# A one-core transformer block: slot numbers spread through DRAM instead of a table turned on TensorE, and a new order at the end

### What is the reference?

```python
x = x + tanh(g_xattn) * xattn(ctx, ctx, layernorm(x), Wk, Wv, bv, Wq, bq, Wo, bo)
x = x + tanh(g_ffn) * ffn(layernorm(x), router_w, ...)

def ffn(x, router_w, expert_bias, shared_w1, shared_w2, shared_w3, routed_w1, routed_w2, routed_w3):
    shared_out = (silu(x @ shared_w1) * (x @ shared_w2)) @ shared_w3     # hidden 512
    scores = sigmoid(x @ router_w)
    _, top_idx = top_k(scores + expert_bias, 2)
    gates = sum(one_hot(top_idx) * take_along_axis(scores, top_idx)[..., None], axis=-2)
    for w1, w2, w3, g in experts:                                        # 16 experts, hidden 128
        routed_out += (silu(x @ w1) * (x @ w2)) @ w3 * g[:, None]
    return shared_out + routed_out
```

### Which lines change?

The slot numbers are cast to bf16 on GpSimd, written to DRAM by a DMA, and read back by a second DMA as one row of 1,024 on each of 96 partitions; VectorE compares each row with the slot number of its partition, which gives `slot_hotT` itself. `turn_slots`, `copy_slots`, `slot_hot_bf` and `ident_bf` go. ScalarE issues three of the six expert loads. At the end, `pick_up` and what follows it move ahead by one chunk's work; one gated output goes through ScalarE (`scaled`) and GpSimd (an add) instead of VectorE; the splitting of `y_parts` is shared out over VectorE, ScalarE and GpSimd; and the last adds are reordered.

```diff
@@ SyncE @@
-                listed_expert[0:1, :], engines=[mybir.EngineType.SP], min_val=0, max_val=E - 1,
+                listed_expert[0:1, 0:DENSE + 1], engines=[mybir.EngineType.SP], min_val=0, max_val=E - 1,
...
-            for i in (0, *range(DENSE, LISTED), *range(1, DENSE)):
+            for i in (0, DENSE, 1):
                 load_expert(i, listed[i])
+            sp.wait_ge(slot_bf_ready, 1)
+            sp.dma_start(slots_dram.rearrange("(p b) -> p b", b=B), slot_bf[:, :]).then_inc(slots_written, 16)
+            sp.wait_ge(slots_written, 16)
+            sp.dma_start(slot_rows[:, :, :].rearrange("p s b -> p (s b)"), slots_dram[None, :].to_broadcast([ROWS, P * B])).then_inc(slots_read, 16)
@@ GpSimd @@
+            pool.tensor_tensor(slot_of_row[:, :], slot_ident[:, :], slot_number[:, :], ALU.mult).then_inc(slot_of_row_ready, 1)
...
-            pool.wait_ge(slot_hot_ready, 1)
-            for t in range(2):
-                pool.tensor_copy(slot_hot_bf[:, 4 * t:4 * t + 4, :, :],
-                                 slot_hot[:, 4 * t:4 * t + 4, None, :].to_broadcast([P, 4, PARTS, SLOTS])).then_inc(slot_hot_bf_ready, 1)
+            pool.wait_ge(slot_ready, 1)
+            pool.tensor_copy(slot_bf[:, :], slot[:, :]).then_inc(slot_bf_ready, 1)
             pool.wait_ge(y_rest_ready, 1)
             pool.tensor_copy(y_parts[SLOTS:2 * SLOTS, :], y_rest[SLOTS:2 * SLOTS, :]).then_inc(y_middle_ready, 1)
+            pool.wait_ge(y_second_ready, 1)
+            pool.tensor_tensor(y_parts[2 * SLOTS:ROWS, :], y_rest[2 * SLOTS:ROWS, :], y_second[2 * SLOTS:ROWS, :], ALU.subtract)\
+                .then_inc(y_last_ready, 1)
+            pool.wait_ge(sum_added, 2)
+            pool.wait_ge(scaled_ready, 1)
+            pool.tensor_tensor(acc[:, 4:6, :], acc[:, 4:6, :], scaled[:, :, :], ALU.add).then_inc(third_added, 1)
@@ ScalarE @@
-            for k in range(9, SHARED):
+            for k in range(9, 13):
                 silu(k)
+            act.wait_ge(listed_expert_ready, 1)
+            _, listed = nc.values_load_multi_w_load_instructions(
+                listed_expert[0:1, DENSE + 1:LISTED], engines=[mybir.EngineType.Activation], min_val=0, max_val=E - 1,
+                skip_runtime_bounds_check_because="four bits")
+            for k in range(13, SHARED):
+                i = DENSE + 1 + k - 13
+                act.dma_start(tile_w[:, i, :], routed_w[bass.ds(listed[k - 13], 1), :, :].rearrange("e p f -> (e p) f")).then_inc(w_loaded[i], 16)
+                silu(k)
...
-            copy_slots(0)
             silu(FIRST)
-            copy_slots(1)
...
+            nc.scalar.copy(y_second[2 * SLOTS:ROWS, :], y_rest[2 * SLOTS:ROWS, :]).then_inc(y_second_ready, 1)
+            silu(FIRST + 3)
+            silu(SECOND)
+            act.wait_ge(dense_gate_ready, 1)
+            act.wait_ge(down_done, FIRST + 3)
+            for i in range(2):
+                last = nc.scalar.mul(scaled[:, i, :], bank[Y_BANK[2]][:, i * D:(i + 1) * D], dense_gate[:, 4 + i:5 + i])
+            last.then_inc(scaled_ready, 1)
@@ VectorE @@
+            def spread_slots(t):
+                dve.wait_ge(slots_read, 16)
+                half = slice(t * P // 2, (t + 1) * P // 2)
+                nc.vector.tensor_scalar(slot_hotT[:, :, half].rearrange("p b s -> p s b"), slot_rows[:, half, :], slot_column[0:ROWS, 0:1], None,
+                                        ALU.is_equal).then_inc(slot_hotT_ready, 1)
...
             moments_x2(3)
+            dve.wait_ge(slot_of_row_ready, 1)
+            nc.vector.reduce_sum(slot_column[:, :], slot_of_row[:, :], AX).then_inc(slot_column_ready, 1)
...
             join_picked()
+            count_pairs()
             share(FIRST)
-            count_pairs()
+            spread_slots(0)
+            hide_picked()
+            spread_slots(1)
+            copy_pick_hid()
             share(FIRST + 1)
-            hide_picked()
             add_first(0)
-            copy_pick_hid()
             share(FIRST + 2)
             add_first(1)
+            part_picked()
             share(FIRST + 3)
-            part_picked()
-            add_first(2)
             share(SECOND)
-            add_first(3)
-            share(SECOND + 1)
             add_summed(0)
             add_summed(1)
+            share(SECOND + 1)
+            add_first(3)
             share(SECOND + 2)
             add_second(0)
+            add_second(1)
             share_last()
-            for g in range(1, G):
-                add_second(g)
+            add_second(2)
+            add_second(3)
@@ TensorE @@
             def dense_down(n, g):
                 k = (FIRST, SECOND)[n] + g
                 pe.wait_ge(hid_ready, k + 1)
-                if FIRST + 2 <= k < SECOND + 2:
+                if k == SECOND:
+                    pe.wait_ge(scaled_ready, 1)
+                elif k == SECOND + 1:
+                    pe.wait_ge(acc_ready, 6)
+                elif k in (FIRST + 2, FIRST + 3):
                     pe.wait_ge(acc_ready, 2 * (k - FIRST - 1))
...
             turn_picked()
-            turn_slots(0)
             dense_up(0, 0)
-            turn_slots(1)
+            pick_up()
             share_down(15)
             dense_up(0, 1)
-            pick_up()
-            pe.wait_ge(slot_hotT_ready, 2)
+            turn_pick_hid()
             dense_down(0, 0)
+            pick_down()
             dense_up(0, 2)
-            turn_pick_hid()
             dense_down(0, 1)
-            pick_down()
+            sum_picked()
             dense_up(0, 3)
-            sum_picked()
+            dense_up(1, 0)
             dense_down(0, 2)
-            dense_up(1, 0)
+            return_picked()
+            dense_up(1, 1)
             dense_down(0, 3)
-            dense_up(1, 1)
-            return_picked()
             dense_up(1, 2)
             dense_down(1, 0)
+            dense_down(1, 1)
             up_last()
-            dense_down(1, 1)
             dense_down(1, 2)
             dense_down(1, 3)
```

More of the change, by code:

```diff
@@ L58, in flamingo_block @@
     PICK_BANK = 2
-    TURN_BANK = (0, 5)
+    slots_dram = nc.dram_tensor("slots_dram", [P * B], BF16, kind="Internal").ap()
     with ExitStack() as stack:
@@ L90, in flamingo_block @@
         before = sb("before", [P, P], BF16)
-        ident_bf = sb("ident_bf", [P, P], BF16)
         slot_number = sb("slot_number", [P, SLOTS])
@@ L147, in flamingo_block @@
         slot_hot = sb("slot_hot", [P, B, SLOTS])
-        slot_hot_bf = sb("slot_hot_bf", [P, B, PARTS, SLOTS], BF16)
+        slot_bf = sb("slot_bf", [P, B], BF16)
+        slot_rows = sb("slot_rows", [ROWS, P, B], BF16)
+        slot_of_row = sb("slot_of_row", [P, SLOTS])
+        slot_column = sb("slot_column", [P, 1])
         key_total = sb("key_total", [P, 8], I32)
@@ L176, in flamingo_block @@
         acc = sb("acc", [P, B, D])
+        scaled = sb("scaled", [P, 2, D])
         final = sb("final", [P, B, D])
@@ L251, in flamingo_block @@
         slot_hot_ready = sem("slot_hot_ready")
-        slot_hot_bf_ready = sem("slot_hot_bf_ready")
+        slot_bf_ready = sem("slot_bf_ready")
+        slots_written = sem("slots_written")
+        slots_read = sem("slots_read")
+        slot_of_row_ready = sem("slot_of_row_ready")
+        slot_column_ready = sem("slot_column_ready")
         picked_done = sem("picked_done")
@@ L271, in flamingo_block @@
         y_last_ready = sem("y_last_ready")
-        slot_hot_turned = sem("slot_hot_turned")
         slot_hotT_ready = sem("slot_hotT_ready")
@@ L281, in flamingo_block @@
         sum_added = sem("sum_added")
+        dense_gate_ready = sem("dense_gate_ready")
+        scaled_ready = sem("scaled_ready")
+        third_added = sem("third_added")
         final_ready = [sem(f"final_ready{g}") for g in range(G)]
@@ L406, in _ @@
                                base=0, pattern=[[1, P]], channel_multiplier=-1).then_inc(pick_consts_ready, 1)
-            pool.tensor_copy(ident_bf[:, :], ident[:, :]).then_inc(pick_consts_ready, 1)
             pool.iota(slot_number[:, :], pattern=[[1, SLOTS]], base=1, channel_multiplier=0,
@@ L411, in _ @@
             for i in range(2, STRIPS):
-                pool.wait_ge(pick_consts_ready, 2 + i)
+                pool.wait_ge(pick_consts_ready, 1 + i)
                 pool.tensor_tensor(slot_ident[:, :], slot_ident[:, :], ident[:, i * SLOTS:(i + 1) * SLOTS], ALU.add)\
                     .then_inc(pick_consts_ready, 1)
-            pool.wait_ge(pick_consts_ready, 2 + STRIPS)
+            pool.wait_ge(pick_consts_ready, 1 + STRIPS)
+            pool.tensor_tensor(slot_of_row[:, :], slot_ident[:, :], slot_number[:, :], ALU.mult).then_inc(slot_of_row_ready, 1)
             pool.tensor_copy(slot_sum[:, :, :], slot_ident[:, None, :].to_broadcast([P, PARTS, SLOTS])).then_inc(slot_sum_ready, 1)
@@ L418, in _ @@
             pool.memset(over_weight[:, DENSE:8], 0.0).then_inc(pick_consts_ready, 1)
-            pool.wait_ge(pick_consts_ready, 4 + STRIPS)
```

(43 more changed lines are left out.)

### What does the profiler show before the change?

One profiled execution on the slowest core, in us unless ns is written; L12 is line 12 of the kernel. 1 busy time (PEld: TensorE's weight loads), 2 busy tenths in 40 slices (PEclk: granted clock), 3 DMA queues, 4 the chain that ended last, 5 costly groups with the idle time before them and its releaser, 6 DMA issues.

```text
span 57.8 us, 1236 instructions
## 1 busy us (share of the span) xinstructions
PE 53.3 (92%) x368; PEld 45.0 (78%) x368; DVE 39.3 (68%) x169; ACT 24.5 (42%) x74; POOL 22.2 (38%) x53
## 2 busy tenths in 40 slices
PE   4998799999999999999999999999999999999800
PEld 1346599977989999998499999897896879899700
DVE  0009999999893979432259989692655765989940
ACT  0442667886899541325532312224454213224100
POOL 4403159998975979990020065342000001000000
PEclk9999999999999999999999999999999999999999
DMA  0599974000000000000000000328850000000253
GB/s 0 123 318 276 311 316 166 0 0 0 0 17 0 0 0 0 0 0 0 6 0 0 0 0 0 58 95 274 196 210 0 0 0 0 0 0 17 69 179 115
DMA packets 4695, 3.97 MB, mean 69 GB/s; under 512 B 336, under 2 KB 4560, under 8 KB 4688
## 3 DMA queue, kind: packets, MB, share of 16 engines
q1 hardware_dynamic: 4112, 3.47, 19.9%
q10 hardware_dynamic: 576, 0.41, 2.9%
HBM read 3.36 MB, written 0.52 MB: 67 GB/s over the span
## 4 chain that ended last, share of the span: by engine, by line
PE 71%; DVE 17%; DMA 6%; issue 1%; DVEq 0%
PE bank L972 18%; PE bank L973 17%; PE bank L986 13%; PE bank L1013 7%; DMA x_sb<-in_x_dram 6%; DVE stats L599 4%; DVE xn L615 4%; PE bank L944 2%; DVE mean_var L603 2%; DVE var_eps L606 2%; PE bank L950 2%; PE bank L924 1%; PE bank L937 1%; PE bank L1031 1%; DVE final L787 1%
## 5 line engine op out<-in xcount | busy, mean ns | idle before, releaser
L503 ACT ACTIVATE silu_t<-bank 128x256 f32<-128x256 f32 x23 | 8.9, 385 | 18.3 <-PE bank L973 17.4
L752 DVE TENSOR_TENSOR hid<-silu_t,bank 128x256 f32<-128x256 f32 x23 | 9.5, 418 | 8.6 <-ACT silu_t L503 5.5
L986 PEld LDWEIGHTS bank<-shared_sb,hid 128*128 128x128 f32 x64 | 9.2, 191 | 1.3 <-issue 0.4
L986 PE MATMUL bank<-shared_sb,hid 128*128 128x128 f32 x64 | 10.1, 281 | 0.0
L972 PE MATMUL bank<-x2nT,shared_sb 128*128 128x256 f32 x32 | 9.6, 383 | 0.0
L973 PE MATMUL bank<-x2nT,shared_sb 128*128 128x256 f32 x32 | 9.5, 379 | 0.0
L973 PEld LDWEIGHTS bank<-x2nT,shared_sb 128*128 128x128 f32 x32 | 6.1, 190 | 0.8
L972 PEld LDWEIGHTS bank<-x2nT,shared_sb 128*128 128x128 f32 x32 | 4.8, 191 | 0.1
L381 POOL TENSOR_SCALAR x2g<-x,mean_var,rstd 128x128 f32<-128x128 f32 x6 | 4.8, 799 | 0.3
L599 DVE BATCH_NORM_STATS2 stats<-x_sb 128x6 f32<-128x128 f32 x8 | 1.9, 282 | 4.2 <-DMA x_sb<-in_x_dram 4.2
L366 POOL TENSOR_TENSOR rstd<-var_eps,neg_half 128x2 f32<-128x2 f32 x4 | 2.8, 703 | 5.1 <-DVE var_eps L606 4.9
(11 more groups left out here) (158 smaller groups left out, 104.6 us busy)
## 6 DMA issues: line engine op xcount, KB each, us to landing
tile_w<-in_routed_w_dram SPq DMA_DIRECT2D x6, 192.0 KB, 3.3
shared_sb<-in_shared_w_dram SPq DMA_DIRECT2D x1, 768.0 KB, 6.5
out_dram<-final SPq DMA_DIRECT2D x3, 128.0 KB, 1.8
x_sb<-in_x_dram SPq DMA_DIRECT2D x2, 128.0 KB, 3.8
ctx_sb<-in_ctx_dram SPq DMA_DIRECT2D x2, 128.0 KB, 3.8
x_sb<-in_x_dram SPq DMA_DIRECT2D x1, 256.0 KB, 4.5
ctx_sb<-in_ctx_dram SPq DMA_DIRECT2D x1, 256.0 KB, 4.7
params<-in_attn_params_dram ACTq DMA_DIRECT2D x1, 201.0 KB, 3.1
```

The source lines that it names most:

```text
L503: nc.scalar.activation(silu_t[:, k % 3, :], bank[UP_BANK[k % 3]][:, 0:256], ACT.Silu).then_inc(silu_ready, 1)
L752: nc.vector.tensor_tensor(hid[:, k % 3, :], silu_t[:, k % 3, :], bank[UP_BANK[k % 3]][:, 256:512], ALU.mult)\
L986: last = nc.tensor.matmul(dst[:, c * P:(c + 1) * P], hid[:, k % 3, i * P:(i + 1) * P], w3s[:, j, :], start=(j == 0 and c == 0), stop=(j == ...
```

### What were the times without the change?

| measure | value |
|---|---|
| time, median of 3 runs | 59.67 us (59.48 to 61.22) |
| the profiled execution | 59.55 us, span 57.8 us |
| busy: TensorE, weight load | 53.3 us (92%), 45.0 us (78%) |
| busy: VectorE, ScalarE, GpSimd | 39.3, 24.5, 22.2 us |
| chain that ended last, by engine | PE 71%, DVE 17%, DMA 6% |
| granted TensorE clock | 9 tenths or more in every slice |

### What was expected?

TensorE's list after 40.86 us and the adds behind its last matmul were taken to bound the kernel. Some 0.75 us gained, mostly eaten by round-trip waits, moved the end by -0.4 to +0.5 us: 59.4 us, within 58.7 to 60.6 us.

### Faster or slower?

The edit cost 9.3% of the run time.

The changed kernel took 65.28 us (median of 4 runs, 64.82 to 65.98), the kernel before 60.45 us (median of 4 runs, 59.48 to 61.77); the ratio is 1.093 with a 95% interval of 1.082 to 1.105. Slower by 9%, where 59.4 us was forecast, and outside the range of 58.7 to 60.6 us. The span went from 57.8 to 63.1 us.

The account below looks back on a forecast made before the run.

Parts of the forecast that it names:

- The mechanism: TensorE at `turn_pick_hid` waits for the rows, the first comparison and `hide_picked`, as VectorE's list puts the comparison ahead.
- no matmul of the turned table remains on the chain: TensorE's list after 40.86 us: eight turning matmuls removed, 0.22 + 0.22 = 0.44 us on the chain.
- the price of that hold-up: TensorE's wait at `turn_pick_hid`: 0.3 to 1.1 us, and some 0.3 us more behind the second comparison.
- The write: Slot numbers to DRAM, issued at about 38.4 us among expert loads: 2.2 to 2.8 us.
- no other wait binds: In the new end, no wait other than those for the rows and comparisons was to bind.
- The comparison: VectorE's first comparison of the returned rows, ahead of `hide_picked`: about 0.6 us.
- The gain: End of the kernel: some 0.75 us gained where nothing stalls, before the round trip's waits are set against it.
- The 0.6 us of stalls: TensorE between 40.9 and 53.4 us: short stalls the new order could win back, at best 0.6 us.
- The end behind the last up matmuls: Behind the last `hid`, four adds instead of six: about 0.5 us less.
- The way to the slower side that was named: Both transfers contend with expert loads at 3.3 us median each: rows near 45.2 us, kernel about 61.2 us.

### Why was the prediction wrong?

**The main cause.** The changed kernel is 9% slower because its slot numbers return from DRAM 7.7 us after they are computed (38.2 to 45.9 us in the trace after), and VectorE's list has the first comparison, which needs them, ahead of the work that TensorE needs next. TensorE stood still for 2.2 us there and soon after ran 3.4 us at a granted clock of 0.52. Three runs show it. With the old turned table put back and all else of the change kept, the kernel took 60.07 us, 1.004 times the kernel before. With the round trip kept but both comparisons moved behind the work that TensorE waits for, it took 61.56 us instead of 65.28 us. With other numbers sent through DRAM long before, so that the same comparisons never wait, the stretch from the slot numbers to the last add was 18.22 us, against 22.90 us as changed and 17.76 us with the old table.

**The sum.** In that stretch, the 22.90 - 17.76 = 5.14 us that the round trip and the comparisons cost more than the turned table divide so: the comparisons, in place of the turning matmuls, 18.22 - 17.76 = 0.46 us; the wait for the rows and its consequences 22.90 - 18.22 = 4.68 us, of which the slow clock about 1.5 us (from the start of `pick_down` to the end of the chain, 11.99 us as changed and 10.49 us with the wait filled by matmuls on constants), which leaves 3.2 us for the wait itself. The parts interact and each comes from one trace, so these shares are of that order and not exact.

**What held.** The mechanism was forecast: the comparison in VectorE's list holds up `turn_pick_hid` on TensorE. That no matmul of the turned table remains on the chain is right, and so is its size, 0.44 us. The step that failed is the price of that hold-up. The forecast had TensorE wait 0.3 to 1.1 us and some 0.3 us more behind the second comparison; it waited 2.2 and 0.6 us, and then lost about 1.5 us to its clock, which the sum had at nothing. Against it stood a gain that did not come.

**The write (forecast 2.2 to 2.8 us, measured 4.42 us).** This is the largest term that was wrong. The forecast set it between a lone store of 1.7 us and the loads' landings of 2.4 to 3.8 us, as if 2 KB could only be faster than 192 KB. But the write was issued at 38.70 us, when six loads of 192 KB were under way or waiting, and landed at 43.1 us, about when the last of them did (2.8 to 5.5 us from issue to landing). With the loads moved to the start of the kernel the same write took 2.33 us, and a constant table of the same size, written long before the loads, took 1.4 us. How much the loads add varies: in three more traces with the same loads ahead of it the write took 3.0 to 3.6 us. The Trainium skill, page "DMA: Bandwidth & Descriptors", section "Queues, rings and completion order", says that SyncE's and ScalarE's rows of rings are served by the same 16 engines and that each engine consumes a row's descriptors in ring order. The traces agree in that the write was slower behind the loads (3.0 to 4.42 us) than without them (1.4 and 2.33 us); whether the order in the ring or the shared engines hold it back, no run here separates. With a read of 2.79 us (forecast 2.4 us) the rows came at 45.92 us, not at 43.0 to 43.8 us.

**The weights of the picked experts (forecast: no other wait binds).** TensorE reached `turn_pick_hid` at about 45.2 us instead of 43.7 us, of which 0.9 us was a wait at `pick_up` for expert weights, whose loads are now shared between SyncE and ScalarE. It cost nothing here, as the rows came later still.

**The comparison (forecast 0.6 us, measured 1.36 us).** No row stood behind the 0.6 us. The comparison wrote its bf16 elements 128 apart. With the order turned round, reading eight apart and writing in address order, it took 0.68 us. The records of the two VectorE operations behind the comparisons are longer as well, 0.50 against 0.35 us for `pick_hid` and 0.52 against 0.29 us for its copy, but that is overlap: each starts about 0.4 us before the comparison ahead of it ends, and ends 0.1 us after it. So `pick_hid` was done 1.49 us after the rows came, where 0.95 us was forecast, and the copy, held up by the second comparison, made TensorE wait 0.6 us at `pick_down`, where 0.3 us was forecast. The Trainium skill, page "SBUF — State Buffer", section "Door 1: The DMA port swizzle (why `[64,N]` ≈ `[32,N]`)", says that each access which crosses to a new 16-byte line is penalised, and that bf16 can be stepped 8 elements for free. The two traces agree in direction, with 0.68 us for reads 8 apart and 1.36 us for writes 128 apart; that 8 apart costs nothing is not shown, as no run has both sides in address order.

**The clock (not in the sum, measured about 1.5 us).** The forecast let TensorE wait and then go on at full speed. In the trace the wait of 2.2 us is followed, 1.4 us later, by 3.4 us at 0.52, in which an up pair took 2.00 us instead of 0.86 us. Ten matmuls on constants in the wait kept the clock at 1.0 and brought the kernel from 65.28 to 63.46 us. A wait of this size does not always bring the fall: with the elements of the comparisons taken in the other order TensorE waited 2.1 us at the same place, and its clock read 1.0 in the 3.4 us behind. There the 2.1 us stood alone, while in the changed kernel waits of 0.9 and 0.6 us stood around the 2.2 us; that this made the difference is not shown.

**The gain (forecast some 0.75 us, measured next to none).** With the old turned table put back, whose matmuls cost 0.44 us, the new order should by the forecast still have gained some 0.3 us. The time was 1.004 times that of the kernel before, and the stretch 0.17 us shorter. The 0.6 us of stalls that were to be won back were for the most part no stalls of the order: a piece right behind a group of matmuls in strips takes 0.2 us longer than its kind (0.45 or 0.43 us), with the new order and with the old. These are the three in the kernel before (start us, us, what); the last two lie in the part from 40.9 to 53.4 us that the forecast counted:

```profile
40.11 0.64 PE bank L986 x4
...
44.28 0.64 PE bank L1013 x4
...
46.70 0.63 PE bank L972 x2
```

The end behind the last up matmuls did become 0.5 us shorter, as forecast (1.66 us with the old table put back, 2.2 us before), but four of the matmuls that stood there, 0.45 us, now stand ahead of it (`dense_down(1, 1)`).

**The way to the slower side that was named.** It was contention of both transfers with the expert loads, with the rows at 45.2 us and a time of 61.2 us, and slower by over 2% had a chance of 0.14. This is the way that it went, with the rows at 45.9 us. Of the remaining 4 us up to 65.28 us, the later rows (0.7 us), the longer comparison (0.5 us), the wait at `pick_down` (0.3 us) and the clock (1.5 us) make 3.0 us; about 1 us, part of it the missing gain, is not resolved.

**The arithmetic.** The forecast's terms, a gain of 0.75 us against 0.3 to 1.1 us and 0.3 us more, give -0.15 to +0.65 us, not the -0.4 to +0.5 us that it stated, and 59.4 us lies below the middle of either; the write and the read add up to 43.6 us at most, not 43.8 us. Beside a miss of 5.9 us this is small.

### What carries over to other kernels?

A result that comes by DMA belongs in an engine's list behind everything that does not need it; moving two comparisons down the list took the kernel from 65.28 to 61.56 us with the round trip still in it. Price a small transfer by what is queued at that moment, not by its size alone, and a wait of TensorE by the wait plus a slow stretch that may follow it. Before counting a long piece of a busy chain as a stall that a new order can win back, see whether the same kind of piece is long behind the same neighbour elsewhere.

### What did the hardware show that was not expected?

- A write of 2 KB took 2.33 us with the expert loads long done, 1.4 us for constants at 16.1 us, and, in four traces, 3.0 to 4.42 us behind six loads of 192 KB; the round trip through DRAM was 5.0 us at best in the place where the kernel needs it.
- An operation of VectorE that wrote bf16 at steps of 128 elements took 1.36 us, against 0.68 us with the writes in address order and the reads 8 elements apart. The operation behind it started 0.4 us before its end, so its record is longer (0.50 against 0.35 us) without costing more.
- After waits of 0.9, 2.2 and 0.6 us within 6.7 us TensorE ran 3.4 us at half its clock, about 1.5 us lost; matmuls of no use in the longest wait prevented it (63.46 instead of 65.28 us). A wait of 2.1 us alone, in another kernel, was followed by full clock.
